# Routing pairs placed batch by batch in a two-layer transformer kernel, with indirect DMAs as single steps

**Trace summary.** The page is one execution under the profiler, slowest core; times in us unless marked ns, Lnnn a source line. Parts: engine busy times, 40 slices in busy tenths (PEclk is TensorE's granted clock), DMA queues, the critical chain, the costliest instruction groups (busy, mean ns, idle before and its releaser), DMA issues.

```text
span 785.8 us, 12575 instructions
## 1 busy us (share of the span) xinstructions
PE 601.8 (77%) x4396; PEld 393.3 (50%) x4396; DVE 491.9 (63%) x1292; ACT 316.1 (40%) x478; POOL 213.1 (27%) x216
## 2 busy tenths in 40 slices
PE   1488789999869718789087995668899889998664
PEld 0233455565535406679076882125455556555443
DVE  6578776777574614475124336487877777666993
ACT  1110456656346404335043550105555545675221
POOL 5410010100102361100716136511302110344774
PEclk9995899999899967999589998558999999999985
DMA  7625687453301020111113122021211211000000
GB/s 227 172 48 142 135 218 152 82 142 67 63 23 43 28 68 24 30 33 46 57 53 88 42 81 68 29 64 38 81 25 44 63 43 35 13 23 1 14 14 28
DMA packets 47630, 51.92 MB, mean 66 GB/s; under 512 B 6255, under 2 KB 40417, under 8 KB 47537
## 3 DMA queue, kind: packets, MB, share of 16 engines
q1 hardware_dynamic: 45521, 46.91, 23.6%
q0 software_dynamic: 2048, 4.20, 1.7%
HBM read 33.56 MB, written 19.60 MB: 68 GB/s over the span
## 4 chain that ended last, share of the span: by engine, by line
PE 26%; DVE 14%; POOL 6%; issue 5%; DMA 1%; ACT 1%; POOLq 0%; DVEq 0%; ACTq 0%
PE ps L554 4%; PE ps L509 3%; PE ps L533 3%; DVE mx L735 3%; PE ps L1133 2%; PE ps L580 2%; POOL on_all L1334 2%; POOL vraw L1334 2%; PE ps L512 1%; POOL pairs_scratch L1322 1%; PE ps L1123 1%; DVE xn L1031 1%; PE ps L1374 1%; DVE qs L861 1%; DVE qs L863 1%
## 5 line engine op out<-in xcount | busy, mean ns | idle before, releaser
L735 DVE TENSOR_REDUCE mx<-ps 128x1 f32<-128x384 f32 (+3 forms) x352 | 215.2, 637 | 76.1 <-PE ps L512 74.3
L629 ACT ACTIVATE pT<-ps 128x1024 f32<-128x1024 f32 x160 | 162.2, 1023 | 92.8 <-PE ps L537 75.3
L512 PE MATMUL ps<-mask_qk,identb 128*128 128x128 bf16 (+2 forms) x352 | 95.9, 272 | 0.0
L509 PE MATMUL ps<-stA 96*128 96x128 bf16 (+3 forms) x256 | 72.0, 343 | 23.3 <-DVE mx L735 18.4
L509 PE MATMUL ps<-kA,stA 96*128 96x128 bf16 (+3 forms) x256 | 71.0, 336 | 19.4 <-DVE mx L735 17.1
L554 PE MATMUL ps<-pT,vA 128*32 128x512 f32 (+3 forms) x1024 | 78.3, 441 | 0.7 <-ACT pT L629 0.7
L1160 ACT ACTIVATE pT<-ps 128x512 f32<-128x512 f32 x46 | 27.4, 596 | 77.5 <-PE ps L1117 77.5
L554 PEld LDWEIGHTS ps<-pT,vA 128*32 128x32 f32 x1024 | 40.1, 111 | 32.2 <-issue 22.2
L1198 DVE CAST x_hi<-ps 128x128 fp32r<-128x128 f32 x46 | 13.3, 290 | 64.5 <-PE ps L1102 64.2
L1102 PE MATMUL ps<-ident,pT 128*128 128x128 f32 x46 | 14.6, 318 | 50.7 <-DMA pT<-pairs_scratch 38.8
L1133 PE MATMUL ps<-w_sb,pT 128*128 x368 | 50.8, 283 | 0.8 <-ACT pT L1170 0.5
(11 more groups left out here) (277 smaller groups left out, 1167.6 us busy)
## 6 DMA issues: line engine op xcount, KB each, us to landing
stA<-stack_scratch SPq DMA_DIRECT2D x48, 192.0 KB, 3.3
stB<-stack_scratch SPq DMA_DIRECT2D x48, 192.0 KB, 4.4
stack_scratch<-part SPq DMA_DIRECT2D x12, 384.0 KB, 2.7
stack_scratch<-part SPq DMA_DIRECT2D x12, 256.0 KB, 3.0
pT<-pairs_scratch SPq DMA_DIRECT2D x46, 64.0 KB, 1.9
outs_scratch<-pT SPq DMA_DIRECT2D x46, 64.0 KB, 1.5
w_lo<-w_scratch SPq DMA_DIRECT2D x8, 256.0 KB, 5.4
w_sb<-in_L_ffn_W_dram SPq DMA_DIRECT2D x8, 256.0 KB, 5.8
```

Of the source, the lines that this page charges most:

```text
L509: pe.matmul(ps[:, bank, m * w:(m + 1) * w], stA[:, 0, h, qb * P:w], kk[:, 0:w], start=(m == 0), stop=False)
L512: pe.matmul(diagonal, identb[:], mask_qk[:].unsqueeze(1).broadcast_to([P, len(heads), P]), start=False, stop=True).then_inc(a["sc"], 1)
L629: act.activation(dst_, src, ACT.Exp, scale=SCALE).then_inc(a["ex"], 1)
L735: nc.vector.tensor_reduce(mx[:, g % 2, qb, heads[0]:heads[0] + nh], ps[:, S_BANK[n % 2], 0:nh * w].rearrange("p (h k) -> p h k", h=nh), AX ...
```

**Starting point.**

| | us |
|---|---|
| median of 3 runs | 785.44 (785.2 to 790.47) |
| profiled execution: its time | 787.57 |
| profiled execution: its span | 785.8 |
| TensorE matmuls busy | 601.8 (77%) |
| VectorE busy | 491.9 (63%) |
| ScalarE busy | 316.1 (40%) |
| GpSimd busy | 213.1 (27%) |

**Computes.**

```python
x = x + _L0_attn_ref(_layernorm(x), Wqkv, Wout)          # x: [4, 512, 128], 16 heads, causal
x = x + _L0_ffn_ref(_layernorm(x), centroids, Wp, bp, W1, b1, W2, b2)
x = x + _L1_attn_ref(_layernorm(x), Wq, bq, Wk, bk, Wv, bv, Wo, bo)
x = x + _L1_ffn_ref(_layernorm(x), w_gate, w_up, w_down)

def _L0_ffn_ref(x, ...):
    ...                                                   # hyperbolic distances to 8 centroids
    top_v, top_i = jax.lax.top_k(routing_logits, TOP_K)   # TOP_K = 2
    top_w = jax.nn.softmax(top_v, axis=-1)
    comb = jnp.sum(jax.nn.one_hot(top_i, E) * top_w[..., None], axis=2)
    h = jax.nn.gelu(jnp.einsum('bnd,edf->bnef', x, W1) + b1, approximate=False)
    y = jnp.einsum('bnef,efd->bned', h, W2) + b2
    return jnp.einsum('bne,bned->bnd', comb, y)
```

**Modification.** Ranks and positions are computed for each batch (four times, not two); the second batch of a half continues the first one's last partly filled tiles and opens new ones behind. Each half has its own scatter tensor, and its own place for the normalized rows: the first half's rows lie in the place of the second-layer weights of the last two experts, which are loaded after the scatters (LOADX). Each indirect DMA is one step in the common list, spread among attention steps or tiles, with an optional wait until a given tile's transpose. The gathers and the additions are split by batch. TensorE loads the expert register of one tile ahead of that tile, without bounds, where it loaded 23 in a row.

```diff
 def routing_order(b):
-    o = [(n, b, 0, 0) for names in ROUTING for n in names]
-    if b % 2:
-        o += [(n, b // 2, 0, 0) for n in ("CNT", "RANK", "POS", "SCAT")]
-    return o
+    return [(n, b, 0, 0) for names in ROUTING for n in names] + [(n, b, 0, 0) for n in ("CNT", "RANK", "POS")]
+
+def pairs(name, b, tiles=(0,) * 2 * NB):
+    return [(name, b, n, tile) for n, tile in enumerate(tiles)]
...
             if k + 2 == hf * NTL:
-                o += [("REG", hf, 0, 0)] + [("XG", hf * NTL + n, 0, 0) for n in range(XG)]
+                o += [("XG", hf * NTL + n, 0, 0) for n in range(XG)]
         if k + 2 < last:
-            o.append(("XTT", k + 2, 0, 0))
+            o += [("REG", k + 2, 0, 0), ("XTT", k + 2, 0, 0)]
...
-        for hf in range(HALVES):
-            if k - 1 == (hf + 1) * NTL - 1:
-                o.append(("GATH", hf, 0, 0))
...
-    start = 3 * len(steps0[B - 1]) // 8
-    o += of("A0", steps0[B - 1][:start]) + merged(of("A0", steps0[B - 1][start:]), of("M", routing_order(0)))
-    start = len(steps0[B]) // 8
+    o += merged(of("A0", steps0[B - 1]), of("M", routing_order(0)))
     weights = [("SETUP", "WS", e, 0, 0) for e in range(E)]
-    o += of("A0", steps0[B][:start]) + merged(of("A0", steps0[B][start:]), merged(of("M", routing_order(1)), weights))
-    o += of("A0", steps0[B + 1]) + setup("LOADF")
+    half_way = len(steps0[B]) // 2
+    o += merged(merged(of("A0", steps0[B][:half_way]), of("M", routing_order(1))), merged(weights, of("M", pairs("SCAT", 0))))
+    o += merged(of("A0", steps0[B][half_way:] + steps0[B + 1]), of("M", pairs("SCAT", 1)))
+    o += setup("LOADX", "LOADF")
...
-    o += merged(flat(rounds[:12]), of("M", routing_order(2) + routing_order(3)))
+    o += merged(flat(rounds[:4]), of("M", routing_order(2)))
+    o += merged(flat(rounds[4:12]), merged(of("M", routing_order(3)), of("M", pairs("SCAT", 2, range(4, 12)))))
     weights = [("SETUP", n, c, 0, 0) for c in range(3) for n in ("QW", "QV", "TW")]
-    o += merged(flat(rounds[12:NTL + 2]), weights)
-    at = NTL + 2
-    o += flat(rounds[at:at + 4])
-    for t in range(TH):
-        o += rounds[at + 4 + t] + of("M", [("COMB", 0, t, 0)])
-        if t == 3:
-            o += of("A1", first1[:2])
-    at += 4 + TH
-    o += merged(flat(rounds[at:]), of("A1", first1[2:]))
-    start = steps1[0].index(("LN", 2, 0, 0))
-    o += of("A1", steps1[0][:start]) + of("M", [("COMB", 1, t, 0) for t in range(NB)]) + of("A1", steps1[0][start:])
-    o += of("M", [("COMB", 1, t, 0) for t in range(NB, TH)])
-    for s in range(1, B - 1):
+    at = NTL + 3
+    o += merged(flat(rounds[12:at]), merged(of("M", pairs("SCAT", 3, range(12, 20))), weights))
+    o += merged(flat(rounds[at:at + 4]), of("M", pairs("GATH", 0, [at + n // 2 for n in range(8)])))
+    turn = first1.index(("LN", 1, 0, 0))
+    o += rounds[at + 4] + of("M", [("COMB", 0, t, 0) for t in range(NB)])
+    at += 5
+    for n in range(2 * NB):
+        o += rounds[at + n] + of("A1", first1[:turn][2 * n:2 * n + 2]) + of("M", [("GATH", 1, n, at + n)])
+    at += 2 * NB
+    o += flat(rounds[at:at + 2])
+    early = steps1[0].index(("S", 0, 1, 0))
+    late = [("LN", 2, 0, 0), ("NORM", 2, 0, 0)]
+    s0 = [step for step in steps1[0] if step not in late]
+    o += of("M", [("COMB", 1, t, 0) for t in range(NB)]) + of("A1", first1[turn:])
+    o += merged(flat(rounds[at + 2:]), of("A1", s0[:early]))
+    o += of("A1", s0[early:early + 2]) + of("M", pairs("GATH", 2)) + of("A1", s0[early + 2:])
+    o += of("M", [("COMB", 2, t, 0) for t in range(NB)]) + of("A1", late) + of("M", pairs("GATH", 3))
+    at = steps1[1].index(("LN", 3, 0, 0))
+    o += of("A1", steps1[1][:at]) + of("M", [("COMB", 3, t, 0) for t in range(NB)]) + of("A1", steps1[1][at:])
+    for s in range(2, B - 1):
...
-        xe = vraw[:].rearrange("p s n d -> p (s n) d")
-        yg = (xe, on_all[:].rearrange("p s (n d) -> p (s n) d", n=NB))
+        w2_late = w2_sb[:, E - 2:E].rearrange("p e c n -> p (e c) n")
+        xe = (w2_late, vraw[:].rearrange("p s n d -> p (s n) d"))
+        yg = ((xe[1], on_all[:].rearrange("p s (n d) -> p (s n) d", n=NB)), (xe[1], w2_late))
...
-        xs_d = nc.dram_tensor("pairs_scratch", [NTL * P, D], F32).ap()
+        xs_d = [nc.dram_tensor(f"pairs_scratch{hf}", [NTL * P, D], F32).ap() for hf in range(HALVES)]
...
+            elif name == "LOADX":
+                sp.wait_ge(ld_e, 32)
+                sp.wait_ge(scat, 16 * 2 * TH)
+                sp.wait_ge(N["xt"], B + 2)
+                for e in range(E - 2, E):
+                    sp.dma_start(w2_sb[:, e], w2[e].rearrange("(c p) n -> p c n", p=P)).then_inc(ld_e, 16)
...
             elif name == "REG":
-                pe.wait_ge(M["pos"], b + 1)
-                for k in range(NTL):
-                    tiles[b * NTL + k] = pe.value_load(tid_i[0:1, b, k:k + 1], min_val=0, max_val=(E - 1) * F)
+                hf, k = n // NTL, n % NTL
+                if k == 0:
+                    pe.wait_ge(M["pos"], 2 * hf + 2)
+                tiles[n] = pe.value_load(tid_i[0:1, hf, k:k + 1])
...
-            elif name == "SCAT":
-                pool.wait_ge(M["pos"], b + 1)
-                pool.wait_ge(ld_fill, 32)
-                if b:
-                    pool.wait_ge(M["xtt"], b * NTL)
-                for t in range(TH):
-                    for k in range(2):
-                        g_.indirect_dma_start(xs_d, ... pos_i[:, b, k, t:t + 1] ..., xe[:, t, :], None).then_inc(scat, 16)
-            elif name == "GATH":
-                ...
-                for t in range(TH):
-                    for k in range(2):
-                        g_.indirect_dma_start(yg[k][:, t, :], None, ys_d[b], ...).then_inc(ld_yg[t // NB], 16)
+            elif name in ("SCAT", "GATH"):
+                t, k = e // 2, e % 2
+                hf, row = b // 2, b % 2 * NB + t
+                if f:
+                    pool.wait_ge(M["xtt"], f)
+                at = bass.IndirectOffsetOnAxis(ap=pos_i[:, b, k, t:t + 1], axis=0)
+                if name == "SCAT":
+                    if e == 0:
+                        pool.wait_ge(M["pos"], b + 1)
+                        pool.wait_ge(ld_fill, 16 * (1 + HALVES))
+                    g_.indirect_dma_start(xs_d[hf], at, xe[hf][:, row, :], None).then_inc(scat, 16)
                 else:
+                    if e == 0 and b % 2 == 0:
+                        for r in range(YB):
+                            pool.wait_ge(st_y[r], 16 * uses(hf, r, YB))
+                        if hf:
+                            pool.wait_ge(M["y"], HALVES * NTL)
+                            pool.wait_ge(M["acc"], TH)
+                        else:
+                            pool.wait_ge(A[0]["wo"], B)
+                            pool.wait_ge(scat, 16 * 2 * NT)
+                    g_.indirect_dma_start(yg[hf][k][:, row, :], None, ys_d[hf], at).then_inc(ld_yg[b % 2], 16)
```

```diff
+                link(v, v.tensor_tensor(rank[:], rank[:], tokens(count), ALU.add))
+                link(v, v.tensor_tensor(count, count, more, ALU.add))
+                link(v, v.tensor_scalar(step, full, float(P), None, ALU.mult))
+                link(v, v.tensor_tensor(past[:], rank[:], tokens(step), ALU.is_ge))
+                tiles_of(more)
+                link(v, v.tensor_tensor(more, more, full, ALU.subtract))
+                before(end, more)
+                link(v, v.tensor_scalar(end, end, ends[:, E - 1:E], None, ALU.add))
+                link(v, v.tensor_tensor(ends[:, E:2 * E], end, more, ALU.add))
+                link(v, v.tensor_tensor(step, end, full, ALU.subtract))
+                link(v, v.tensor_tensor(step, step, base, ALU.subtract))
+                link(v, v.tensor_tensor(past[:], past[:], tokens(step), ALU.mult))
+                link(v, v.tensor_tensor(past[:], past[:], tokens(base), ALU.add))
+                link(v, v.scalar_tensor_tensor(rank[:], past[:], float(P), rank[:], ALU.mult, ALU.add))
```

More of the change, by code:

```diff
@@ L226, in network_order @@
     o += before + setup("ROWS", "COLS", "CENT", "CENTP", "CENTT", "CNORM") + after + setup("ONES", "LOAD")
-    o += of("A0", steps0[0]) + setup("BROWS") + merged(of("A0", steps0[1]), [("SETUP", "LOADE", e, 0, 0) for e in range(E)]) + of("A0", steps0[2])
-    start = 3 * len(steps0[B - 1]) // 8
-    o += of("A0", steps0[B - 1][:start]) + merged(of("A0", steps0[B - 1][start:]), of("M", routing_order(0)))
-    start = len(steps0[B]) // 8
+    o += of("A0", steps0[0]) + setup("BROWS") + merged(of("A0", steps0[1]), setup("FILL") + [("SETUP", "LOADE", e, 0, 0) for e in range(E)]) + of("A0", steps0[2])
+    o += merged(of("A0", steps0[B - 1]), of("M", routing_order(0)))
     weights = [("SETUP", "WS", e, 0, 0) for e in range(E)]
-    o += of("A0", steps0[B][:start]) + merged(of("A0", steps0[B][start:]), merged(of("M", routing_order(1)), weights))
-    o += of("A0", steps0[B + 1]) + setup("LOADF")
+    half_way = len(steps0[B]) // 2
```

(148 more changed lines are left out.)

4 lines of the change are left out of this document (3 added, 1 removed).

**Estimate beforehand.** It took serial indirect DMAs on GpSimd, not a compute engine, to bound the kernel where the change acts. Terms -14 -22 -14 -3 +7 +3 +2 sum to -41 us, so 744 us, range 728 to 765.

**Outcome.** Change in run time: +0.5%.

The changed kernel takes 790.46 us (median), the kernel before 786.22 us in the same runs: ratio 1.005, 95% interval 1.0038 to 1.0062. The forecast was 744 us. Its profiled execution has a span of 789.4 us (before 785.8).

What follows compares the result with a forecast made beforehand.

Steps and rivals of the forecast that it cites:

- first tile: Start of the first half's tiles: first scatter hidden half fully, half partly behind the attention's end; about 14 us sooner.
- the scatter stall between the halves: Before the second half's tiles: second scatter goes among the first half's tiles, so its stretch of about 22 us goes.
- second gather: After the last tile: next attention's start no longer waits, but two groups of calls still hold GpSimd; 14 us of 20 saved.
- the clock behind it: After the last tile, where the clock was down at 0.50: it falls less, saving 3 us.
- VectorE work: Some 45 more small VectorE operations for each half, where VectorE matters: perhaps 7 us not hidden.
- squeezed routing: Among the first half's tiles: routing of batch 2 squeezed into four tiles costs 3 us.
- the register term: Weights loaded late and the register loads on TensorE's path: 2 us lost together.
- The rival that was named: Unbuffered register load ahead of each tile's transpose costs over 1 us, plus VectorE stalls: 795 us; slower by over 1%, 0.03.
- Routing among the first half's tiles: Batch 2's routing squeezed into four tiles costs 3 us; extra small VectorE operations, perhaps 7 us not hidden over both halves.

**Why the prediction was wrong.**

The forecast was 744 us, and the kernel took 790.5 (786.2 before, so 0.5% more). The sum was: first tile 14 us sooner, the scatter stall between the halves 22 us shorter, the second gather 14 us and the clock behind it 3 us shorter; against that 7 us of VectorE work, 3 us of squeezed routing, and 2 us for weights loaded late together with the register loads. The miss of 46 us has three parts: the register term (16 us), the first tile (20 us) and the second gather (11 us).

Each of the 46 tiles begins with a transpose. The first, the 23rd, the 24th and the last of them split the span into five stretches. Against the kernel before, the changed kernel's are: up to the first tile +6.4 us, the first half's tiles +12.3, the gap between the halves -18.1, the second half's tiles +16.2, and the rest -13.2; together +3.6.

**The main cause that one edit shows: the expert register without bounds, 16 us.** This took back what the rest of the change gained, and it is the term that was sized at 2 us, together with late weights. Giving each tile's load its bounds again, and changing nothing else, took the kernel from 790.5 to 774.6 us, 1.6% faster than before. Without bounds the addresses of a tile's weights take 18 register operations in TensorE's stream, not 8 (with bounds, the two at the load included). A steady tile then takes 3.26 us from transpose to transpose, for 2.51. The unbounded load for each tile, put alone into the kernel before, gave the same 3.26 us and cost 14 us.

**The rival that was named had the right place and the wrong price; that its 795 us came near was luck.** It was that a register load ahead of each tile costs over 1 us. But with bounds a load for each tile is free (2.51 us a tile, as before). With 18 operations and the loads in a row ahead of the tiles, the tile takes 2.90 us; with the load as well 3.26. So TensorE's own stream of loads and register operations is hidden under the matmuls up to a limit, and lengthens the tile beyond; where the limit lies between 8 operations with a load and 18 without, no run shows. The Trainium skill's page "Advanced Engine Details and Errata", section "Sequencer and Instruction Queues", says that other engine instructions can be read and queued while a control instruction executes. The inference from it, that queued matmuls cover a short run of register work and a long one drains them, agrees with the trace: in the steady tiles the load starts 1.35 us ahead of its tile's transpose with bounds, and 0.47 us ahead without.

**The scatter stall between the halves, forecast at -22 us: near, by the trace (-18.1), but it had been covering something.** In the kernel before, the second half's 23 loads ran from 371.8 to 387.2 us, inside the stall of 22.0 us that ended at 395.3, and cost nothing visible there. With the scatters moved and the loads (with bounds) left in a row, TensorE stood 14 us ahead of each half's first tile, the gap shrank by 8.4 us only, and the kernel took 799.6 us. With the loads spread over the tiles and bounded it took 774.6.

**The first tile, forecast 14 us sooner, came 6.4 us later.** This step failed most in size, by 20 us. It reckoned only with the scatter's overlap, and not with what the new order does to the attention that is meant to cover it. The attention's last update of x came at 294.4, where it came at 276.8. Two single edits give back 2.4 and 3.6 us of the 20. The two fills of the scatter tensors, now inside the attention, hold the DMA queue: put early again, they let the first tile come 2.4 us sooner, and the kernel took 787.4 us, 3 to 3.5 us less. The routing of batch 1, squeezed into half a step, makes TensorE wait 14.9 us for VectorE in the middle of the attention: spread out, it let the attention end 9.9 us sooner, and the kernel took 786.2 us, 4 to 5 us less, but the first tile came only 3.6 us sooner. Then the positions (the places of the pairs in the sorted tensor), 10 us later than before, and seven weight loads that SyncE issued ahead of the tile's (3.5 us; two of them are the weights loaded late, priced with the registers at 2 us) set the start. The rest, 14 us, the place of batch 0's routing among it, was not taken apart, and its cause stays open.

**The end of the second gather, forecast -17 us with the clock: a third of it.** From the last tile on, 13.2 us went. But the attention's first steps moved in among the second half's tiles. With the registers mended those tiles still take 10.1 us more than before and the rest 15.7 less, so 5.6 us is what the two bring together, not 17; which of the moved steps costs the 10.1 us was not tested. The clock did fall for less time: between the last tile and 600 us the kernel before spent 55 us at the low level (0.5 of full speed, 1.2 GHz), 51 of them in one stretch, and the one with the registers mended 44 us, 31 and two times 7.

**Routing among the first half's tiles, forecast +3 and a part of 7:** with the registers mended +5.4 us; about right.

With the registers mended the kernel is still 31 us above the forecast (774.6 to 744). The terms for the first tile (7.0 us later there, so 21 off) and the second gather (11 off) are as large as that gap; the other terms nearly cancel.

**What to carry to other kernels.**

An idle stretch that one cause ends may hide other work of the same engine: ask what the engine did in its own stream (loads, register operations, issues) before counting the stretch as gain, since a wait is put down only to what came last. Price a change of addressing by the instruction count of the page (here +10 a tile without bounds) and by the start-to-start time of one repeated step; busy time absorbs slow issue and shows it badly. And work that is put into a stage to fill it delays that stage on in-order engines, so forecast the end of the covering work too.

**What the runs showed of the hardware.**

- 23 register loads from SBUF in a row stop TensorE for 7.6 and 8.0 us, about 0.34 us each; with the two bound operations behind each, for 14.3 and 13.7 us, so about 0.13 us for such an operation ((27.9 - 15.6) / 92). The loads themselves last 0.30 us each in the trace; they start 0.37 us apart bare and 0.65 us apart with the bound operations. The Trainium skill's page "Runtime: NRT & Kernel Launch", section "Instruction fetch mechanics", gives about 200 ns for a register load, but it speaks of loads from HBM; no run here shows one of those.
- The same load among a tile's matmuls costs nothing that shows beside 8 register operations (2.51 us a tile with it and without) and 0.36 us (3.26 - 2.90) beside 18.
- Bounds on a loaded value, which add two operations at the load, save 12 where the value addresses seven operands in a tile (18 operations a tile without, 8 with).
- Two plain DMAs of 1.47 MB lengthen the issue of a 12 KB store behind them from 0.3 to 8.95 us on SyncE's queue; with the fills moved away it is 0.29.
